# An LSTM with the adds behind its transposes all on VectorE, in another order

## The edit

GpSimd's loop over the steps goes. VectorE now adds group 0 whole between its two transposes. The add of group 1 is cut in two: the part for three gates behind the products of group 0, and the part for the output gate behind the output gate of group 0. The order of high h, full h and cell changes, high h waits for one semaphore per group that both the output gate and the tanh of the cell raise, and TensorE's wait for the split x stands only at the start of a chunk.

```diff
-            for t in range(T):
-                pool.wait_ge(turned_ready, NG * t + 1)
-                pool.tensor_tensor(preact[0][:], turned[0][:, :, 0, :], turned[0][:, :, 1, :], ALU.add).then_inc(preact_ready[0], 1)
...
                 def three_gates(n):
-                    act.wait_ge(preact_ready[n], t + 1)
+                    act.wait_ge(preact_ready, NG * t + n + 1)
...
                 def last_gate(n):
+                    if n == 1:
+                        act.wait_ge(o_preact_ready, t + 1)
...
                 def tanh_of_cell(n):
...
-                        .then_inc(cell_tanh_ready, 1)
+                        .then_inc(h_parts_ready[n], 1)
...
-                    if (t + 1) % QUARTER == 0:
+                    if at + 1 == CHUNK:
                         pe.wait_ge(x_ready, (t + 1) // QUARTER + 1)
...
-                def add_halves(n):
+                def add_three(n):
                     dve.wait_ge(turned_ready, nth[n])
-                    dve.tensor_tensor(preact[n][:], turned[n][:, :, 0, :], turned[n][:, :, 1, :], ALU.add).then_inc(preact_ready[n], 1)
+                    dve.tensor_tensor(preact[n][:, 0:6], turned[n][:, 0:6, 0, :], turned[n][:, 0:6, 1, :], ALU.add)\
+                        .then_inc(preact_ready, 1)
+
+                def add_all(n):
+                    dve.wait_ge(turned_ready, nth[n])
+                    dve.tensor_tensor(preact[n][:], turned[n][:, :, 0, :], turned[n][:, :, 1, :], ALU.add).then_inc(preact_ready, 1)
+
+                def add_last(n):
+                    dve.tensor_tensor(preact[n][:, 6:8], turned[n][:, 6:8, 0, :], turned[n][:, 6:8, 1, :], ALU.add)\
+                        .then_inc(o_preact_ready, 1)
...
                 def output_gate(n):
...
-                        .then_inc(o_gate_ready, 1)
+                        .then_inc(h_parts_ready[n], 1)
...
                 def high_of_h(n):
-                    if n == 0:
-                        dve.wait_ge(cell_tanh_ready, nth[0])
+                    dve.wait_ge(h_parts_ready[n], 2 * (t + 1))
...
                 def full_h(n):
-                    if n == 1:
-                        dve.wait_ge(o_gate_ready, nth[1])
-                        dve.wait_ge(cell_tanh_ready, nth[1])
...
                 def low_of_h(n):
-                    if n == 0:
-                        dve.wait_ge(h_feat_ready, nth[0])
-                    else:
-                        dve.wait_ge(h_high_ready, NG * (t + 1) + 2)
+                    dve.wait_ge(h_feat_ready, nth[n])
...
                 turn(0)
+                add_all(0)
                 turn(1)
-                add_halves(1)
                 gate_products(0)
+                add_three(1)
+                new_cell(0)
                 output_gate(0)
-                new_cell(0)
+                add_last(1)
                 gate_products(1)
+                high_of_h(0)
                 new_cell(1)
-                high_of_h(0)
                 full_h(0)
                 output_gate(1)
                 low_of_h(0)
+                high_of_h(1)
                 full_h(1)
-                high_of_h(1)
                 low_of_h(1)
```

More of the change, by code:

```diff
@@ L118, in lstm_kernel @@
         turned_ready = sem("turned_ready")
-        preact_ready = [sem(f"preact_ready{n}") for n in range(NG)]
+        preact_ready = sem("preact_ready")
         gates_ready = sem("gates_ready")
+        o_preact_ready = sem("o_preact_ready")
         o_ready = sem("o_ready")
-        o_gate_ready = sem("o_gate_ready")
         products_ready = sem("products_ready")
         cell_ready = sem("cell_ready")
-        cell_tanh_ready = sem("cell_tanh_ready")
+        h_parts_ready = [sem(f"h_parts_ready{n}") for n in range(NG)]
         h_high_ready = sem("h_high_ready")
@@ L162, in _ @@
                 pool.memset(out_ring[half][:], 0.0).then_inc(out_free[half], 1)
-            for half in range(2):
-                pool.wait_ge(out_free[half], 1)
-            for t in range(T):
-                pool.wait_ge(turned_ready, NG * t + 1)
-                pool.tensor_tensor(preact[0][:], turned[0][:, :, 0, :], turned[0][:, :, 1, :], ALU.add).then_inc(preact_ready[0], 1)
         @block.scalar
```

## What the kernel has to compute

```python
def _L0_cond_ref(x, h0, Wx, Wh, b):          # x (16, 512, 512), h0 (16, 512), Wx, Wh (512, 2048), float32
    xW = jnp.einsum('ntd,dg->ntg', x, Wx) + b
    def step(carry, xw_t):
        prev_h, prev_c = carry
        a = xw_t + prev_h @ Wh
        i = sigmoid(a[:, :H]); f = sigmoid(a[:, H:2*H]); o = sigmoid(a[:, 2*H:3*H]); g = tanh(a[:, 3*H:])
        next_c = f * prev_c + i * g
        next_h = o * tanh(next_c)
        return (next_h, next_c), next_h
    _, hs = jax.lax.scan(step, (h0, zeros), swapaxes(xW, 0, 1))
    return swapaxes(hs, 0, 1)
return x + _L0_cond_ref(x, cond_1024, Wx, Wh, b)
```

## Baseline

| | before |
|---|---|
| median of 3 runs, us | 1969.94 (1966.04 to 1971.7) |
| profiled execution, us | 1969.25 |
| its span, us | 1967.5 |
| TensorE busy | 1895.6 us, 96% |
| TensorE weight loads busy | 1682.2 us, 86% |
| VectorE busy | 1708.7 us, 87% |
| ScalarE busy | 1021.3 us, 52% |
| GpSimd busy | 237.9 us, 12% |
| the chain that ended last | TensorE 95%, VectorE 2% |

### Profiler output for the unedited kernel

How to read it: one execution, slowest core, us unless ns; L and a number is a source line. 1 busy time by engine, 2 the same in 40 slices (tenths; PEclk the granted TensorE clock), 3 DMA queues, 4 the chain that set the end, 5 groups by cost and what they waited for, 6 DMA issues and landing times.

```text
span 1967.5 us, 145698 instructions
## 1 busy us (share of the span) xinstructions
PE 1895.6 (96%) x65588; PEld 1682.2 (86%) x65588; DVE 1708.7 (87%) x8715; ACT 1021.3 (52%) x4241; POOL 237.9 (12%) x526
## 2 busy tenths in 40 slices
PE   1999999999999999999999999999999999999998
PEld 0888888888888888888888888888888888888887
DVE  8888888888888888888888888888888888888887
ACT  4455555555555555555555545555555555555554
POOL 0111111111111111111111111111111111111111
PEclk9999999999999999999999999999999999999999
DMA  5000000000000000000000000000000000000000
GB/s 198 15 26 21 21 26 21 21 23 24 21 21 26 21 21 26 21 21 23 23 21 21 26 21 21 26 22 21 21 26 21 21 25 21 21 21 26 18 13 15
DMA packets 39216, 51.56 MB, mean 26 GB/s; under 512 B 4416, under 2 KB 36160, under 8 KB 38592
## 3 DMA queue, kind: packets, MB, share of 16 engines
q1 hardware_dynamic: 37152, 37.77, 6.0%
q10 hardware_dynamic: 1440, 4.49, 0.6%
HBM read 25.46 MB, written 16.78 MB: 21 GB/s over the span
## 4 chain that ended last, share of the span: by engine, by line
PE 95%; DVE 2%; issue 1%; DMA 1%; ACTq 0%; ACT 0%; DVEq 0%
PE acc L265 45%; PE acc L271 27%; PE acc L277 23%; DMA wh<-in_wh 1%; DVE wx_low L345 0%; DVE wh_low L345 0%; DVE turned L443 0%; PE x_sums L318 0%; DVE products L451 0%; DVE wh_low L343 0%; DVE preact L447 0%; DVE gates L461 0%; DVE w_tops L331 0%; DVE wx_low L343 0%; DVE o_gate L456 0%
## 5 line engine op out<-in xcount | busy, mean ns | idle before, releaser
L265 PE MATMUL acc<-wx_high,x_halves 128*32 128x256 f16 x16384 | 937.2, 273 | 5.2 <-ACT acc L208 2.6
L265 PE MATMUL acc<-wx_low,x_halves 128*32 128x256 f16 x16384 | 935.5, 273 | 0.5 <-issue 0.3
L271 PE MATMUL acc<-wh_low,h_halves 128*32 128x256 f16 x16384 | 722.9, 274 | 21.9 <-DVE wh_low L345 4.0
L277 PE MATMUL acc<-wh_high,h_halves 128*32 128x256 f16 x16384 | 719.4, 273 | 0.7 <-issue 0.4
L222 ACT ACTIVATE gates<-preact 128x96 f32<-128x96 f32 x1024 | 290.4, 284 | 800.6 <-POOL preact L168 773.3
L443 DVE STREAM_TRANSPOSE turned<-acc 128x256 f32<-128x256 f32 x1024 | 460.8, 450 | 192.8 <-PE acc L277 183.0
L271 PEld LDWEIGHTS acc<-wh_low,h_halves 128*32 128x32 f16 x16384 | 384.0, 96 | 165.1 <-DVE h_halves L468 138.8
L265 PEld LDWEIGHTS acc<-wx_high,x_halves 128*32 128x32 f16 x16384 | 465.3, 97 | 26.7 <-ACT acc L208 9.6
L265 PEld LDWEIGHTS acc<-wx_low,x_halves 128*32 128x32 f16 x16384 | 465.1, 97 | 11.2 <-issue 3.9
L277 PEld LDWEIGHTS acc<-wh_high,h_halves 128*32 128x32 f16 x16384 | 423.3, 96 | 31.6 <-issue 2.8
L168 POOL TENSOR_TENSOR preact<-turned 128x128 f32<-128x128 f32 x512 | 235.3, 460 | 1724.5 <-DVE turned L443 1724.5
(11 more groups left out here) (61 smaller groups left out, 295.2 us busy)
## 6 DMA issues: line engine op xcount, KB each, us to landing
out<-out_ring SPq DMA_DIRECT2D x128, 128.0 KB, 1.7
x_ring<-in_x SPq DMA_DIRECT2D x120, 128.0 KB, 2.3
wx<-in_wx ACTq DMA_DIRECT2D x4, 512.0 KB, 8.1
wx<-in_wx SPq DMA_DIRECT2D x4, 512.0 KB, 8.1
wh<-in_wh SPq DMA_DIRECT2D x4, 512.0 KB, 16.7
wh<-in_wh ACTq DMA_DIRECT2D x4, 512.0 KB, 17.2
x_ring<-in_x SPq DMA_DIRECT2D x2, 512.0 KB, 16.5
b_rows<-in_b ACTq DMA_DIRECT2D x1, 256.0 KB, 21.3
```

The source lines that it names most:

```text
L265: pe.matmul(acc[par][n][32 * j:32 * j + 32, 0:GL], x_halves[:, slot, c], w[:, c, n * Q + j], start=False, stop=False, skip_group_check=True)
L271: pe.matmul(acc[par][n][32 * j:32 * j + 32, 0:GL], h_halves[1 - par][:, c, 0:2], w_low["wh"][:, c, n * Q + j], start=False, stop=False, sk ...
L277: last = pe.matmul(acc[par][n][32 * j:32 * j + 32, 0:GL], h_halves[1 - par][:, c, 1:3], w_high["wh"][:, c, n * Q + j], start=False, stop=c ...
```

## Expected

The prediction took a loop through high h of group 0 to set the step, beside a TensorE 96% busy. About 0.04 us in each of 512 steps, 20 us, gave 1949 us, between 1922 and 1977.

## Measured

New time over old: 0.9842, so faster.

| | before | after |
|---|---|---|
| median, us | 1967.99 (4 runs, 1963.18 to 1971.7) | 1935.63 (4 runs, 1933.6 to 1940.79) |
| ratio, 95% interval | | 0.9842 [0.9819, 0.9865] |
| span of the profiled execution, us | 1967.5 | 1934.7 |
| VectorE busy | 1708.7 us, 87% | 1816.8 us, 94% |
| GpSimd busy | 237.9 us, 12% | 2.6 us, 0% |

The kernel is 1.6% faster, about 32 us, or 0.06 us in each of the 512 steps. The steps are read from the starts of the transposes of group 0 in the two traces.

What follows compares the result with a forecast made beforehand.

Steps and rivals of the forecast that it cites:

- the loop through high h of group 0: Transpose of group 0, add, gates, cell, tanh, high h, ten runs of four matmuls, transpose again: 3.72 us, TensorE needing about 3.5.
- The shift of high h: VectorE's add of group 0 ends 0.2 us earlier, gates of group 1 come 0.1 later; high h about 0.12 us earlier.
- low h caps the gain: TensorE awaits low h of group 0 four matmul runs after its start; 0.05 to 0.08 us of the gain left.
- the unfavourable case: Late gates of group 1 push both low parts of h back 0.04 us or more; 1990 us, chance of slower 0.18.
- the half of the steps with side work: VectorE goes straight from side work, such as the 0.41 us maximum, into the transpose; less than 0.05 to 0.08 us gained.

## Review

### Why the prediction was right, and what it missed

The forecast was 1949 us, a gain of 20 us; measured were 1935.63 us and a gain of 32 us. Offsets below count in us from the start of the transpose of group 0.

- **What bounds the kernel before was right.** The forecast took the loop through high h of group 0 to set the step, with TensorE waiting for it although 96% busy. With high h of group 0 moved from 2.01 to 2.24 us (the new cell of group 1 put ahead of it) the step grew from 3.64 to 3.81 us and the kernel took 2007.32 us.
- **The shift of high h was right.** 0.12 us earlier was expected, from an add that ends 0.2 us earlier and gates of group 1 that come 0.1 us later. Read were 0.14 us, 0.22 us and 0.09 us. The second transpose slipped by 0.03 us, where 0.04 was expected.
- **That low h caps the gain was right, but the cap was only half described.** 0.05 to 0.08 us were to be left of it, because TensorE awaits low h of group 0; 0.08 us are. Low h of group 0 took only about 0.03 us of the 0.14. The other 0.03 us went to low h of group 1, which the forecast named for the unfavourable case alone. In the kernel after, low h of group 1 sets the step: with separate semaphores for output gate and tanh it came 0.11 us later and high h of group 0 only 0.05, and the step grew by 0.11 us. That the left-over size came out right is in part luck.
- **The term that was mis-sized is the half of the steps with side work.** There the forecast expected less than 0.05 to 0.08 us and took 0.04 us as the mean, 20 us in all, since VectorE goes straight from its side work into the transpose. The steps with side work got the same 0.08 us: the transpose followed the start of the 0.41 us maximum after 0.40 us, where it had taken 0.46 us before. VectorE had that slack, and back-to-back rows hadn't shown it. Only two positions in 16 paid. At position 8 the step stays at 3.72 us, since one more matmul of TensorE, for the scale of the next chunk, stands ahead of the recurrent part. At position 14 it grows to 3.77 us, since the gates now wait for ScalarE's bias placing.
- **What was left out is what the new order needs.** High h of group 0 used to wait for the tanh alone. In the new order that no longer covers the output gate, and the joint semaphore covers both with one wait. The forecast had no term for this; with the joint semaphore none was due, but the order pays only with it, and a later theory that a second wait costs nothing was wrong. With separate semaphores, and so two waits ahead of high h, the step was 3.75 us. With TensorE's old wait for x restored as well, the kernel took 1986.78 us, slower than the kernel before (ratio 1.0106), at the same step of 3.75 us.

**The main cause** of the measured 1.6% is that high h of group 0 comes earlier, at 2.01 us in a step instead of 2.15, and TensorE, which waited for it, starts as much earlier; the low parts of h let 0.08 us of that through. High h comes earlier for two reasons: the products of group 0 start at 1.13 us instead of 1.35, behind an earlier add and no longer behind the add of group 1, and the new cell of group 1, which waits for its products, no longer stands ahead of high h. It takes the parts together. VectorE's add for group 0 alone, in the old order, made the kernel slower (1983.69 us, ratio 1.0065), as the products stayed behind the add of group 1. The new order with GpSimd's add made it 3.1% slower (2033.37 us), as the add of group 1 now waited for the late gates of group 0. The split of the second add is worth 0.04 us of each step (1955.44 us without it). The joint semaphore is worth 0.11 us of each step in the new order, and nothing in the old one (ratio 0.9992, step 3.72 us with it alone), where only full h of group 1 had two waits. Not tested alone is that high h of group 1 now stands ahead of full h of group 1.

**Two bounds account for every run.** In the kernel before, the next transpose starts 1.57 us behind high h of group 0; in the kernel after, 0.70 us behind low h of group 1. With these two figures, taken from those two kernels, the later of the two bounds gives the measured median step of the other seven to within 0.01 us as well:

| | high h of group 0 | low h of group 1 | later of the two bounds | median step |
|---|---|---|---|---|
| kernel before | 2.15 | 2.95 | 3.72 | 3.72 |
| the same with the joint semaphore | 2.15 | 2.95 | 3.72 | 3.72 |
| the same with VectorE's add for group 0 | 2.18 | 2.98 | 3.75 | 3.75 |
| kernel after | 2.01 | 2.94 | 3.64 | 3.64 |
| second add whole | 2.05 | 2.98 | 3.68 | 3.68 |
| two semaphores (with and without TensorE's old wait) | 2.06 | 3.05 | 3.75 | 3.75 |
| cell of group 1 ahead of high h | 2.24 | 3.04 | 3.81 | 3.81 |
| GpSimd's add kept | 2.22 | 3.16 | 3.86 | 3.86 |

The offsets are medians of the starts over the 512 steps of each trace. The change moved high h of group 0 so far forward that low h of group 1 became the bound.

**Why the second wait costs in one order and not in the other:** in the new order high h starts right behind the end of its tanh, 0.04 to 0.06 us with one wait and 0.10 us with two. In the old order full h of group 1, which had the two waits, was still behind low h of group 0, and the tanh had ended before that instruction started. The Trainium skill, page "Perfetto Trace Analysis", section "Identifying Dependency Chains", says that an instruction that waits on several engines may have separate semaphore instructions inserted ahead of it. The traces leave semaphore instructions out of the busy rows, so they show the delay and not that instruction; they agree in so far as the delay comes with the second wait and goes with it. What within VectorE takes the 0.05 us stays open, and so does whether the order of the two waits matters.

### What to carry to other kernels

Moving an operation to a faster engine may not pay while its consumer stands behind other work: here the consumer, the products of group 0, had to move up in the same change, and each half alone made the kernel slower. Test both halves alone and together before judging either. Put other ready work into the gap where an engine waits for a result anyway, as the second part of the add and high h do here. Where an instruction on the critical path starts the moment its last input arrives, try one semaphore that all its producers raise, and wait once. When a start is moved forward, look up which later arrival takes over as the bound; here it was low h of group 1.

### What the runs showed of the hardware

A second semaphore wait ahead of a VectorE instruction cost about 0.05 us when the last input had just come: 0.10 us from the tanh's end to the start of high h, against 0.04 and 0.06 us. Two such places in a step, one behind the other on the same path, made 0.11 us: 3.75 against 3.64. A pair of waits ahead of an instruction whose inputs were there before the instruction ahead of it had started cost nothing (it started 0.12 us behind the start of that instruction with two waits, 0.13 us with one). A busy row isn't the time to the next instruction's start either: VectorE's maximum is recorded as 0.41 us in both kernels, and the next transpose began 0.46 us behind its start in the kernel before, where it still waited for the accumulator, and 0.40 us in the kernel after. A weight load of TensorE that waited for a part of h started 0.05 us behind the end of the VectorE instruction that wrote it.
